# Second attention: two float32r parts instead of three bfloat16 parts, two heads on the two halves of TensorE's rows

## What was changed

q and k are split into two parts of twelve bits, kept as float32 and read by TensorE as float32r; four products of parts take 32 rows instead of 72. Two heads share a tile: the even one in rows 0 to 63, the odd one in rows 64 to 127, and consecutive matmuls alternate between the halves. The maxima blocks are issued two at a time, after both of their banks are free, and the values products stand between the two pairs of a step. The maximum is split in two parts as well (three small VectorE operations instead of six), and turned by a transpose.

```diff
-PARTS = 3
+PARTS = 2
 # between the attentions
-    rest = sb("rest", [P, 2, 2, GC])
-    part = sb("part", [P, 2, PARTS, GC], BF16)
+    part = sb("part", [P, 2, PARTS, GC])
...
-            for src, ready, done, j in ((full, full_done, hi_done, 0), (rest, r1_done, mid_done, 1),
-                                        (rest, r2_done, lo_done, 2)):
-                for k in range(2):
-                    act.wait_ge(ready, 2 * g + k + 1)
-                    if j == 0:
-                        act.wait_ge(stored[k], 16 * g)
-                    s = full[:, k, :] if j == 0 else rest[:, k, j - 1, :]
-                    act.activation(part[:, k, j, :], s, ACT.Copy).then_inc(done, 1)
+            for k in range(2):
+                act.wait_ge(full_done, 2 * g + k + 1)
+                act.wait_ge(stored[k], 16 * g)
+                act.activation(part[:, k, 0, :].bitcast(F32R), full[:, k, :], ACT.Copy).then_inc(hi_done, 1)
...
-                dve.wait_ge(lo_done, 2 * g)
-                dve.tensor_tensor(rest[:, k, 0, :], full[:, k, :], part[:, k, 0, :], ALU.subtract).then_inc(r1_done, 1)
+                dve.tensor_tensor(part[:, k, 1, :], full[:, k, :], part[:, k, 0, :], ALU.subtract).then_inc(lo_done, 1)
...
-            for k in range(2):
-                dve.wait_ge(mid_done, 2 * g + k + 1)
-                dve.wait_ge(r1_done, 2 * g + k + 1)
-                dve.tensor_tensor(rest[:, k, 1, :], rest[:, k, 0, :], part[:, k, 1, :], ALU.subtract).then_inc(r2_done, 1)
 # second attention
-    FULL = 96
+    PASS = 2 * PARTS * D1 + 1
+    FULL = PASS + PARTS
...
-    qa = sb("qa", [P, SPB, G, N], BF16)
-    ka = sb("ka", [P, SPB, G, N], BF16)
+    qa = sb("qa", [P, SPB, G // 2, N], F32R)
+    ka = sb("ka", [P, SPB, G // 2, N], F32R)
...
+    def where(c):
+
+        return 2 * (c // 32) + c % 2, c % 32 // 4, c // 2 % 2
...
-        def chunk(s, hg, c, kind="c"):
-
-            a, k, h = c // 16, c // 2 % KB, c % 2
-            free = freed(s, (kind, c))
-            if free is not None:
-                pe.wait_ge(unit_read, free)
-            pe.matmul(ps_q[bank(s, (kind, c))][:, :], qa[0:FULL, hg, a, k * P:(k + 1) * P],
-                      ka[0:FULL, hg, a, h * 512:(h + 1) * 512], start=True, stop=True).then_inc(unit_ready, 1)
+        def chunks(s, hg, c, kind="c"):
+
+            for u in (c, c + 1):
+                if freed(s, (kind, u)) is not None:
+                    pe.wait_ge(unit_read, freed(s, (kind, u)))
+            for u in (c, c + 1):
+                a, k, h = where(u)
+                r = slice(64 * (a % 2), 64 * (a % 2) + PASS)
+                pe.matmul(ps_q[bank(s, (kind, u))][:, :], qa[r, hg, a // 2, k * P:(k + 1) * P],
+                          ka[r, hg, a // 2, h * 512:(h + 1) * 512], start=True, stop=True).then_inc(unit_ready, 1)
...
-                mm = pe.matmul(ps_t[k][:, a, :], ka[:, hg, 2 * k + a, kb * P:(kb + 1) * P],
-                               qa[:, hg, 2 * k + a, h * HALF:(h + 1) * HALF], start=True, stop=True)
+                r = slice(64 * a, 64 * a + FULL)
+                mm = pe.matmul(ps_t[k][:, a, :], ka[r, hg, k, kb * P:(kb + 1) * P],
+                               qa[r, hg, k, h * HALF:(h + 1) * HALF], start=True, stop=True)
...
-                some(1, step)
+                some(step)
...
                 scores(s, hg, step, 0)
-                some(1, step)
                 scores(s, hg, step, 1)
-                some(1, step)
                 if step:
                     values(s, hg, step - 1, range(G))
                 elif not first:
                     values(s - 1, hg - 1, STEPS - 1, range(G))
-                some(2, step)
+                some(step)
...
-            own.wait(own.done(dve.tensor_copy(mp[:, m, :, 0, :], nm[:, m, :, :])))
-            own.wait(own.done(dve.tensor_tensor(nr[:, m, :, :], nm[:, m, :, :], mp[:, m, :, 0, :], ALU.subtract)))
-            own.wait(own.done(dve.tensor_copy(mp[:, m, :, 1, :], nr[:, m, :, :])))
-            own.wait(own.done(dve.tensor_tensor(nm[:, m, :, :], nr[:, m, :, :], mp[:, m, :, 1, :], ALU.subtract)))
-            dve.tensor_copy(mp[:, m, :, 2, :], nm[:, m, :, :]).then_inc(m_split, 1)
+            own.wait(own.done(dve.tensor_copy(mp[:, m, :, 0, :].bitcast(F32R), nm[:, m, :, :])))
+            dve.tensor_tensor(mp[:, m, :, 1, :], nm[:, m, :, :], mp[:, m, :, 0, :], ALU.subtract).then_inc(m_split, 1)
```

More of the change, by code:

```diff
@@ L12 @@
 I32 = mybir.dt.int32
+F32R = mybir.dt.float32r
 ALU = mybir.AluOpType
@@ L918, in between_attentions @@
     hi_done = sem("hi_done")
-    r1_done = sem("r1_done")
-    mid_done = sem("mid_done")
-    r2_done = sem("r2_done")
     lo_done = sem("lo_done")
@@ L972, in group @@
                 pool.wait_ge(rot_done, 4 * g + 2 * k + 2)
-                pool.wait_ge(r1_done, 2 * g)
+                pool.wait_ge(lo_done, 2 * g)
                 pool.tensor_tensor(full[:, k, :], rot[:, k, 0, :], rot[:, k, 1, :], ALU.add).then_inc(full_done, 1)
@@ L1150, in layer1_attention @@
     TURN_O0, TURN_O1 = 11, 2
-    LOADS = 2 * PARTS * PARTS
+    LOADS = 2 * 2 * PARTS * PARTS
     assert sum(CHUNKS) == G * KB * 2
@@ L1201, in layer1_attention @@
     ident = sb("ident_c", [P, P])
-    identb = sb("identb_c", [P, P], BF16)
-    qa = sb("qa", [P, SPB, G, N], BF16)
-    ka = sb("ka", [P, SPB, G, N], BF16)
+    qa = sb("qa", [P, SPB, G // 2, N], F32R)
+    ka = sb("ka", [P, SPB, G // 2, N], F32R)
     vg = sb("vg", [P, 2, KB, G, 32])
@@ L1208, in layer1_attention @@
     nm = sb("nm", [P, 2, 2, KB])
-    nr = sb("nr", [P, 2, 2, KB])
-    mp = sb("mp", [P, 2, 2, PARTS, KB], BF16)
-    mT = sb("mT", [2 * PARTS * KB, 2, P], BF16)
+    mp = sb("mp", [P, 2, 2, PARTS, KB])
+    mT = sb("mT", [2 * PARTS * KB, 2, P])
     oT = sb("oT1", [P, HALF])
@@ L1233, in layer1_attention @@
     dve_step = sem("dve_step_c")
-    OWN_TURN = 5 * 2
+    OWN_TURN = 2 * 2
+    def where(c):
+        return 2 * (c // 32) + c % 2, c % 32 // 4, c // 2 % 2
     def turned_m(s, m):
@@ L1247, in _ @@
         sp.dma_start(ident[:, :], io["ident"]).then_inc(consts, 16)
-        sp.dma_start(identb[:, :], io["identb"]).then_inc(consts, 16)
         def load(b, hg):
@@ L1254, in load @@
                 for j in range(PARTS):
[L1255 to L1258, removed]
+                    for a in range(2):
+                        r = slice(2 * PARTS * D1 * 2 * a + (i * PARTS + j) * D1, 2 * PARTS * D1 * 2 * a + (i * PARTS + j + 1) * D1)
+                        for dst, src in ((qa, parts_dram[0, i]), (ka, parts_dram[1, j])):
+                            sp.dma_start(dst[r, hg, :, :].bitcast(F32), src[chans, bass.ds(b * N, N)].rearrange(
+                                "(k a d) t -> a d k t", k=2, a=2)[a]).then_inc(loaded[hg], 16)
         def place(s, hg):
@@ L1266, in place @@
                     rows = slice(a * PARTS * KB, (a + 1) * PARTS * KB)
-                    sp.dma_start(qa[FULL:FULL + PARTS, hg, 2 * m + a, :], mT[rows, m, :]).then_inc(m_placed[hg], 16)
+                    sp.dma_start(qa[64 * a + PASS:64 * a + FULL, hg, m, :].bitcast(F32), mT[rows, m, :]
+                                 ).then_inc(m_placed[hg], 16)
         def turn(i, hg, last_batch):
@@ L1282, in _ @@
         sp.wait_ge(filled_q, SPB)
-        sp.wait_ge(filled_k, SPB + 1)
+        sp.wait_ge(filled_k, SPB)
         place(-1, 0)
@@ L1298, in _ @@
         for hg in range(SPB):
-            pool.memset(ka[64:P, hg, :, :].rearrange("p a t -> p (a t)").bitcast(F32), 0.0).then_inc(filled_k, 1)
+            pool.memset(ka[:, hg, :, :].bitcast(F32), 1.0).then_inc(filled_k, 1)
         pool.wait_ge(filled_k, SPB)
-        pool.memset(ka[FULL:FULL + PARTS, :, :, :], 1.0).then_inc(filled_k, 1)
-        pool.wait_ge(filled_k, SPB + 1)
         pool.memset(vg[:, :, :, :, :], 0.0).then_inc(vg_done, 1)
@@ L1375, in turn_m @@
             pe.wait_ge(m_split, 2 * s + m + 3)
-            pe.matmul(turned_m(s, m), mp[:, m, :, :, :].rearrange("p a j k -> p (a j k)"), identb[:, :],
-                      start=True, stop=True).then_inc(unit_ready, 1)
+            pe.transpose(turned_m(s, m), mp[:, m, :, :, :].rearrange("p a j k -> p (a j k)"),
+                         ident[:, :]).then_inc(unit_ready, 1)
         def scores(s, hg, step, k):
@@ L1419, in turn, with some @@
             done = 0
-            def some(n, step):
+            def some(step):
                 nonlocal done
-                upto = min(done + n, 4 * step + 4, len(to_come))
-                for at, kind, c in to_come[done:upto]:
+                upto = min(done + 2, 4 * step + 4, len(to_come))
+                if done < upto:
+                    at, kind, c = to_come[done]
                     if (kind, c) == ("n", 0):
@@ L1428, in some @@
                         pe.wait_ge(loaded[at], 16 * LOADS * (b + 1))
-                    chunk(s, at, c, kind)
+                    chunks(s, at, c, kind)
                 done = max(done, upto)
             for step in range(STEPS):
-                some(1, step)
```

(21 more changed lines are left out.)

## The computation

```python
B, N, D, H = (4, 1024, 128, 16); Dh = D // H      # N as it arrives here
q = split(x @ Wq + bq); k = split(x @ Wk + bk); v = split(x @ Wv + bv)
q = _rope(q); k = _rope(k)
scores = jnp.einsum('bhnd,bhmd->bhnm', q, k) / jnp.sqrt(jnp.float32(d))
weights = jax.nn.softmax(scores, axis=-1)
inter = jnp.einsum('bhnm,bhmd->bhnd', weights, v)
return inter.transpose(0, 2, 1, 3).reshape(b, n, d) @ Wo + bo
```

## The kernel as it stood

| | |
|---|---|
| time, median of 3 | 2659.44 us |
| profiled execution, its time | 2656.09 us |
| profiled execution, its span | 2654.2 us |
| TensorE busy | 2176.7 us (82%) |
| VectorE busy | 1766.1 us (67%) |
| ScalarE busy | 1301.5 us (49%) |
| GpSimd busy | 1000.2 us (38%) |
| 1290 to 1480 us (between the attentions): TensorE / VectorE busy, granted clock | 80.67 / 111.92 us of 190, 0.64 |
| 1480 to 2300 us (second attention): TensorE / VectorE / ScalarE busy, granted clock | 784.07 / 687.55 / 513.21 us of 820, 0.97 |

### Its profile

One profiled execution on the slowest core, in us unless ns is written; L12 is line 12 of the kernel. 1 busy time (PEld: TensorE's weight loads), 2 busy tenths in 40 slices (PEclk: granted clock), 3 DMA queues, 4 the chain that ended last, 5 costly groups with the idle time before them and its releaser, 6 DMA issues. The chain is left out here.

```text
span 2654.2 us, 50599 instructions
## 1 busy us (share of the span) xinstructions
PE 2176.7 (82%) x15076; PEld 1373.2 (52%) x15077; DVE 1766.1 (67%) x4310; ACT 1301.5 (49%) x2700; POOL 1000.2 (38%) x1492
## 2 busy tenths in 40 slices
PE   3999999999999999999554699999999999741790
PEld 2787787778777877877422132233233223230460
DVE  3666666666666666666476788888888888163234
ACT  1555555555555555555222066666666666500440
POOL 3666676667666666766423200000000000014005
PEclk9999999999999999999666599999999999855895
DMA  3000000000000000000111421121121110210112
GB/s 115 7 13 11 11 5 11 11 11 5 11 11 6 10 11 11 5 11 11 30 48 53 55 32 19 24 33 19 26 31 19 24 14 1 99 49 26 42 42 65
DMA packets 96029, 68.77 MB, mean 26 GB/s; under 512 B 50752, under 2 KB 83008, under 8 KB 95296
## 3 DMA queue, kind: packets, MB, share of 16 engines
q1 hardware_dynamic: 88272, 60.82, 11.1%
q0 software_dynamic: 2048, 4.20, 0.5%
q10 hardware_dynamic: 5616, 2.56, 0.3%
HBM read 50.20 MB, written 16.94 MB: 25 GB/s over the span
## 5 line engine op out<-in xcount | busy, mean ns | idle before, releaser
L1481 DVE TENSOR_REDUCE cmax<-ps_q 128x1 f32<-128x512 f32 x1024 | 640.8, 682 | 95.4 <-PE ps_q L1370 93.5
L1335 ACT ACTIVATE pT<-ps_t 128x1024 f32<-128x1024 f32 x512 | 496.3, 1021 | 335.7 <-PE ps_t L1386 335.6
L459 ACT ACTIVATE pr<-ps_s,nmax 128x320 f32<-128x320 f32 x512 | 265.1, 523 | 416.2 <-DVE nmax L747 414.7
L1370 PE MATMUL ps_q<-ka,qa 96*128 96x512 bf16 x1024 | 378.4, 400 | 48.5 <-DMA ka<-parts_dram 31.2
L576 POOL TENSOR_SCALAR pr<-pr,prec 128x320 f32<-128x320 f32 x512 | 314.7, 626 | 0.0
L1386 PE MATMUL ps_t<-qa,ka 128*128 128x512 bf16 x1024 | 305.7, 381 | 5.8 <-DMA qa<-mT 5.2
L334 PE MATMUL ps_s<-KT,qT 128*128 (+1 forms) x2048 | 308.7, 277 | 0.0
L334 PEld LDWEIGHTS ps_s<-KT,qT 128*128 128x128 f32 x2048 | 283.9, 193 | 19.8 <-issue 13.2
L1308 POOL COPY vg<-v 128x36 f32<-128x36 f32 (+1 forms) x128 | 20.7, 218 | 724.4 <-PE ps_o L1397 724.2
L1397 PE MATMUL ps_o<-pT,vg 128*32 128x512 f32 x2048 | 272.9, 605 | 0.4 <-ACT pT L1335 0.4
L1370 PEld LDWEIGHTS ps_q<-ka,qa 96*128 96x128 bf16 x1024 | 85.1, 97 | 358.4 <-DVE cmax L1481 267.7
(11 more groups left out here) (238 smaller groups left out, 3348.3 us busy)
## 6 DMA issues: line engine op xcount, KB each, us to landing
qa<-parts_dram SPq DMA_DIRECT2D x144, 64.0 KB
ka<-parts_dram SPq DMA_DIRECT2D x144, 64.0 KB
gV<-gk_dram SPq DMA_DIRECT2D x66, 128.0 KB, 2.9
parts_dram<-part SPq DMA_DIRECT2D x16, 384.0 KB, 2.8
w<-in_w SPq DMA_DIRECT2D x2, 2048.0 KB, 10.5
xg<-xs_dram SPq DMA_DIRECT2D x40, 64.0 KB, 1.8
xs_dram<-zeros SPq DMA_DIRECT2D x39, 64.0 KB, 2.0
ys_dram<-yo ACTq DMA_DIRECT2D x39, 64.0 KB, 1.5
```

The source lines that it names most:

```text
L459: e = act.activation(pr[:, p % 2, a * KEYS:(a + 1) * KEYS], ps_s[p % 2][:, a, 0:KEYS], ACT.Exp, bias=nmax[:, p % 2, a:a + 1], scale=1.0, a ...
L1335: act.activation(pT[:, step % 2, 2 * k:2 * k + 2, :], ps_t[k][:, :, :], ACT.Exp, scale=SCALE1).then_inc(t_exp, 1)
L1370: pe.matmul(ps_q[bank(s, (kind, c))][:, :], qa[0:FULL, hg, a, k * P:(k + 1) * P], ka[0:FULL, hg, a, h * 512:(h + 1) * 512], start=True, st ...
L1481: dve.tensor_reduce(cmax[:, a, k, h:h + 1], ps_q[bank(s, (kind, c))][:, :], AX.X, ALU.max, negate=True).then_inc(unit_read, 1)
```

## Forecast, written ahead of the run

It took VectorE, waiting only 0.35 us of a 2.84 us second-attention step, as the bound, with TensorE nearly full. Savings of 34, 10 and 9 us, together 53 off 2659, gave 2606 us, range 2562 to 2710.

## Measured

The kernel now needs 15.0% more time.

The kernel after takes 3099.14 us (median of 4, 3039.16 to 3136.28) against 2658.94 us before: 1.150 times as long, 95% interval 1.138 to 1.162. Its executions lie unusually far apart, and the longer ones are those with the lower mean granted clock of TensorE (0.782 in the one of 3039.16 us, 0.744 in the longest); the ratio leaves out the two longest.

What follows compares the result with a forecast made beforehand.

Steps and rivals of the forecast that it cites:

- the step's chain: Second attention: pair, VectorE's maximum, semaphore, next pair, scores and values sum to 2.64 us; 2.7 taken, saving 34 us over 240 steps.
- The allowance for the weights: Second attention's step: two four-byte weight loads per pair, 141 ns each, one after the other, would make it about 2.8 us.
- the products' pace and the overlap: Second attention: if float32r keeps bf16 pace and pairs go side by side, four pairs take 0.9 us instead of 1.8.
- The way to the other side that was named: Second attention: float32r at half bf16 pace or pairs not overlapping; step 3.3 us, kernel 2750 us; slower given 0.25.
- The second subtraction that leaves VectorE's loop: Between the attentions: 1.28 us for two subtractions in each of eight groups; one leaving saves 9 us after the copies.
- The 10 us for the smaller splits of the maximum: Three fewer small VectorE operations per split, 0.21 us each, 32 splits: up to 20 us, half of it counted.

## Afterwards

### Why the prediction was wrong

**The main cause of the outcome: TensorE's clock stays at half for most of the second attention, because the new products use few of the array's rows.** The prediction worked with full-clock durations throughout; it had no term for the clock, and gave no reason for leaving it out. That is the step that failed. The traces, over the second attention from the first maximum read to the last output written:

| kernel | rows of maxima / scores products | time, median | second attention | mean granted clock there | TensorE busy there |
|---|---|---|---|---|---|
| before | 96 / 128 | 2658.94 us | 825.3 us | 0.97 | 95% |
| new order alone, still bfloat16 | 96 / 128 | 2840.49 us | 1007.0 us | 0.97 | 81% |
| before, with five of nine products of parts left out | 32 / 35 | 3218.18 us | 1353.6 us | 0.60 | 99% |
| after | 33 / 35 | 3099.14 us | 1306.3 us | 0.54 | 82% |
| after, in the order of before | 33 / 35 | 2846.94 us | 1025.5 us | 0.63 | 98% |
| after, three more products a step over 33 rows | 33 / 35 | 3052.37 us | 1272.3 us | 0.61 | 95% |
| after, three more products a step over 128 rows | 33 / 35, added 128 | 2762.69 us | 945.7 us | 0.95 | 92% |

Two pairs carry the cause. With the order, the bfloat16 type and the number of products of before kept, and only the rows (and with them the loads) cut, the clock went from 0.97 to 0.60. With the same three added products over 128 rows instead of 33, it went from 0.61 to 0.95 and the kernel from 3052.37 to 2762.69 us. Whether the rows of the products count or those of their weights' loads was not separated; both changed together.

Stalls of TensorE show the same. The kernel before, after 2.15 us without work ahead of 1919.95 us, had a clock of 0.83 over the next 10 us and 1.00 again behind them. The changed kernel with products over 128 rows added fell at a stall of 2.56 us ahead of 1978.97 us and was back before 2000 us. The changed kernel in the order of before fell at a stall of 2.31 us ahead of 2074.36 us and stayed at 0.50 until about 2231 us, with TensorE busy nearly all the time. These are single events of three traces, and no run tried them.

How much goes with the clock: of the 440 us lost (3099.14 - 2658.94), 3099.14 - 2762.69 = 336 us; with each of the four executions of the kernel after in place of their median it is 276 to 374 us. It is a slight undercount, as the added products lengthen the step by 0.05 us.

The Trainium skill, "TensorE: Matmul & The Clock Gate", Part 1, has a hardware monitor set the array's clock by how busy the engine has been, half when idle and full when busy. The two levels agree with the granted clock here, 0.50 and 1.00. Busy time as the trace records it does not decide it here: with the new order alone, in bfloat16, TensorE was busy 163.51 us of a stretch of 200 and the clock stood at 1.00, while over few rows it stood at 0.51 with TensorE busy 200.00 of 200. The measurement decides.

**The remaining 104 us (2762.69 - 2658.64, the kernel before measured beside it) fit the new order at full clock: the step's chain was under-sized.** The prediction summed 2.64 us for a step and took 2.7; the changed kernel's own full-clock stretch shows 3.18. Term by term, predicted and measured: from a pair of maxima blocks to the next one, over VectorE's first maximum, 1.10 and 1.28 us (the pair reaches VectorE after 0.54 us, not 0.43, and between the maximum's end and the next pair lie 0.10 us, not 0.05, a term for which no row was given); the pair ahead of the scores, 0.22 and 0.34; both scores pairs 0.44 and 0.56; values 0.88 and 1.00. The last could have been read ahead of the change, as the values products took 1.00 us up to the next maxima block in the kernel before as well:

```profile
1801.85 1.07 PE L1397 MATMUL ps_o<-pT,vg 128*32 128x512 f32 x8
1802.85 0.11 PEld L1370 LDWEIGHTS ps_q<-ka,qa 96*128 96x128 bf16 x2 [0.84 <-DVE cmax L1481]
```

Why the pair and the scores pairs each took 0.12 us more than forecast stays open. The allowance for the weights, two loads of 141 ns one after the other, is not what happened: the two loads of a pair took 0.19 us together, side by side. With the 128-row products added the step is 3.23 us; 0.39 us over the old 2.84 on 240 steps is 94 us of the 120.4 by which the second attention is longer (945.7 against 825.3), and it begins 13.4 us earlier. The other 26 us are not divided up. Had the order of before been kept, the step would have been 2.70 us at full clock, as the kernel after in the order of before shows; there no block waits for two banks at once. The order alone, put into the bfloat16 kernel, cost 181 us (2840.49 us).

**Right in mechanism: the products' pace and the overlap.** That float32r products keep the bfloat16 pace and two go side by side on the two halves of the rows holds: at full clock two took 0.50 us where two bfloat16 ones, one after the other, take 0.60, and four scores products 0.64 us where four in bfloat16 took 1.03. The Trainium skill, "TensorEngine Tiling (Array Packing)", Tiling Modes, says that two tiles of 64 rows work independently; the trace agrees. The way to the other side that was named, half pace or no overlap (2750 us), did not happen; the loss came by one that wasn't named.

**Right in size: between the attentions.** The second subtraction that leaves VectorE's loop was forecast to shorten each group of 512 tokens by about 1.1 us (9 us in all). From the first group's sum of its feed-forward (128x512, on VectorE) to the eighth's it took 117.2 us before and 107.3 after, 9.9 us less. The first maximum began 14.6 us earlier; the other 5 us were not traced further. The 10 us for the smaller splits of the maximum can't be seen, as VectorE now waits 569.6 us ahead of its maxima anyway.

### What to carry to other kernels

Before packing or shortening contractions, ask what they leave TensorE doing between its other work: here eight products a step over 96 and 128 rows held 2.4 GHz, eight over 32 to 35 rows ran at 1.2 GHz for most of the stage however full the engine was, and every product of the stage, changed or not, paid for it (the values products 991 ns instead of 605). A sum at full-clock durations should have a second line at half clock whenever the rows used fall, and the granted clock of the stage is the first row to read afterwards. And two blocks that wait for two of three banks leave VectorE and TensorE waiting for each other in turn; with one block per bank the same products had a step of 2.70 us instead of 3.18.

### What the runs showed of the hardware that was not expected

Adding work made a kernel faster: three products a step over 128 rows brought 3099.14 us down to 2762.69.

The clock may rise and stay up for a while without a change in the steps. While maxima blocks ran, it rose twelve times in the four kernels whose maxima and scores products all use 32 to 35 rows and to which no product over 128 rows was added: at about 1876 and 2353 us in the kernel after, 1584, 1662 and 2652 with three more products over 33 rows, 2060 and 2231 in the order of before, and five times in the bfloat16 kernel with few rows. Each time the rise lies in or right behind the four 128x128 transposes of the output, which use all rows. From the timeline of the kernel after in the order of before, TensorE alone:

```profile
2229.43 0.79 PE L1361 MATMUL ps_q<-ka,qa 33*128 33x512 f32 x1
2230.15 1.09 PE L1399 MATMUL ps_q<-ident_c,oT 128*128 128x128 f32 x4
2231.18 0.50 PE L1361 MATMUL ps_q<-ka,qa 33*128 33x512 f32 x1
```

A maxima product took 0.79 us ahead of them and 0.50 behind. This fits the rows as the cause, but it is no test of it: the same transposes come twice in each set, mostly without a rise, and no run changed them. How long the clock then stayed up also differed, from some 14 us to more than 250, with the same steps. In this last trace it was at half clock nearly all the time up to 2231 us and full from there to the stage's end.
